# A delta-rule attention and mixture-of-experts kernel: VectorE's order of expert steps, routing, statistics by tile, and the last batch's tail with rounded down products

## The chip, the cores and the metric

The kernel runs on one core of a Trainium2 chip. The metric is the device time of one execution in microseconds (us), as the median of several runs. The core's engines work beside each other, each with its own list of instructions, and meet at semaphores: TensorE (PE; its weight loads are listed as PEld), VectorE (DVE), ScalarE (ACT), GpSimd (POOL) and SyncE (SP), which issues most DMA transfers.

## The reference, cut to what matters

Input x is 4 batches of 512 tokens with 256 channels. Per batch:

```
q, k, v = silu(short_conv(x @ Wq)), silu(short_conv(x @ Wk)), silu(short_conv(x @ Wv))   # 8 heads of 32
q, k = l2norm(q), l2norm(k);  beta = sigmoid(x @ Wb)
o = delta_rule(q, k, v, beta)              # a recurrence over the tokens, state 32x32 per head
x1 = x + (o * rsqrt(mean(o*o) + eps) * norm_w) @ Wo
x2 = layernorm(x1)
probs = softmax(x2 @ Wr)                   # 8 experts
w, idx = top_k(probs, 2);  w = w / sum(w)
y = sum over e of combine[e] * ((silu(x2 @ Wg[e]) * (x2 @ Wu[e])) @ Wd[e])      # inner width 176
out = layernorm(x2 + y)
```

## The kernel before, in words

The delta rule is computed in 16 chunks of 32 tokens (`NC`), for two halves of the channels (`HG`). Each chunk needs the inverse of a 32x32 triangular system; VectorE computes all of them at once, one system per partition (`invert_small`, `invert_level`, `halves_of_8`, `invert_large`, lines 940 to 1043), and ends with the transpose of L1043, for which TensorE waits with `TT_done` before it can `solve` (L399). Then follow the recurrence over the chunks, the outputs, their norm (`take_output`, `roots`, `normalise_o`), the output projection (`out_projection`, L465), the sum with x (`add_x`, L1159), the first layer norm, the transposes of x2 and the router (`shift_logits`, `route`, L1195 to L1233).

The experts of batch m run as steps n = 0 to 38 (`experts(m, n)` on TensorE L513, ScalarE L647, VectorE L1235). A step is one expert of one tile of 128 tokens: TensorE multiplies x2 by gate and up weights in three rounded (`F32R`) products of 352 columns for each half of the channels (`three`, L329), ScalarE writes `sg` (silu) and `uc` (scaled by the routing weight `cw`), and VectorE multiplies two experts' results into `h` at every odd step (L1244). `h` (128 x 1408) is transposed on TensorE in chunks of 4, 4 and 3 blocks (`transposes`, L494, into `ph`), copied by ScalarE into `hT` (L664), and multiplied with the down weights in full float32 (`down`, L503, L510). `TRANSPOSE_AT` and `DOWN_AT` say at which step modulo 8 each chunk comes: transposes of tile t at steps 8t + 6, 8t + 9 and 8t + 11, down projections at 8t + 8, 8t + 11 and 8t + 13. At 8t + 14 VectorE adds the tile's result to x2 and takes its statistics (L1248, L1250).

Every engine's order is written out by hand in its `body(b, prepares, step)`. Steps 0 and 1 of batch b close the body of b. Steps 2 to 15 of batch b - 1 run during the inversion of batch b: TensorE does them in one row (L530), and VectorE distributes them over the stages of `invert_large` by the table `AT_STAGE` (L215): the k-th call of its `step()` runs `AT_STAGE[k]` steps. Further steps lie in the solve, the recurrence and behind it; steps 32 to 38 follow the output projection. The last batch has no successor: its steps 2 to 38 are a tail of their own, and then `output_norm` (L1183) and one store of 512 KB. Batches 0 to 2 prepare the next batch beside the recurrence (`prepares`); the last does not. Semaphores on VectorE's own results go through `Own`: `own(ins)` counts, `own.wait()` waits for all counted.

`HELD = 8` buffers of `sg` and `uc` bound how far ScalarE can run ahead of VectorE. The wait in `transposes` for `h_done` makes TensorE depend on VectorE's `h`.

## Time and profile before

| what | us |
|---|---|
| median of 3 runs (lowest, highest) | 589.3 (589.07, 593.31) |
| the profiled execution: its time | 590.17 |
| the profiled execution: its span | 588.4 |
| TensorE busy, share of the span | 437.2 (74%) |
| TensorE weight loads busy | 384.3 (65%) |
| VectorE busy | 395.6 (67%) |
| ScalarE busy | 214.9 (37%) |

Times in the profile count from the start of the span. The batches' bodies end near 169, 293, 419 and 523 us, and the tail runs from there to 588.4. A busy TensorE is not TensorE at its peak, since matmuls overlap and their ends are modelled: start-to-start distances say more than durations. A float32 matmul leaves two records, a rounded one leaves one. The clock that TensorE was granted is 1.00 at 2.4 GHz and 0.50 at 1.2 GHz.

### The profile page before, as it was taken

How to read it: one execution, taken by the hardware profiler on the slowest of the kernel's cores; microseconds unless marked ns; L12 is line 12 of the kernel's file. 1: busy time of each engine (PE TensorE's matmuls, PEld its weight loads, DVE VectorE, ACT ScalarE, POOL GpSimd, SP SyncE). 2: the span in 40 equal slices, each digit the busy share in tenths (PEclk: the TensorE clock that was granted, in tenths of full speed). 3: DMA queues.
4: the chain of work that ended last, by engine and by line, in shares of the span. 5: the costliest groups of instructions: out<-in, count | busy, mean ns of one | idle time of the engine just before them, and what ended most of it. 6: DMA issues, size and time to landing. Idle time of an engine off the chain costs nothing.

```text
span 588.4 us, 17705 instructions
## 1 busy us (share of the span) xinstructions
PE 437.2 (74%) x7928; PEld 384.3 (65%) x7928; DVE 395.6 (67%) x900; ACT 214.9 (37%) x489; POOL 41.1 (7%) x44
## 2 busy tenths in 40 slices
PE   4514078337498886899597959898797978879993
PEld 3314066226397765788596748797796857779993
DVE  3897976877988366968879576698684334662223
ACT  3802224601154255332352364242442423244441
POOL 2401002201000022000000040010000000000000
PEclk9955579756789796999887988999697999969998
DMA  9140000010000001100000101000002000000001
GB/s 269 36 135 4 0 3 3 12 63 4 0 0 1 4 3 37 38 4 2 0 1 1 41 2 37 3 2 2 0 1 74 4 2 4 1 12 25 1 1 36
DMA packets 14827, 12.82 MB, mean 22 GB/s; under 512 B 2080, under 2 KB 14752, under 8 KB 14752
## 3 DMA queue, kind: packets, MB, share of 16 engines
q1 hardware_dynamic: 13200, 11.67, 6.3%
q8 instruction: 62, 1.02, 0.7%
q10 hardware_dynamic: 1552, 0.03, 0.2%
q14 instruction: 13, 0.11, 0.1%
HBM read 9.60 MB, written 2.10 MB: 20 GB/s over the span
## 4 chain that ended last, share of the span: by engine, by line
PE 56%; DVE 32%; issue 6%; ACT 5%; DMA 1%; ACTq 0%; DVEq 0%
PE pa L339 16%; PE py L510 10%; PE pg L331 9%; PE pg L333 7%; PE pg L332 7%; DVE big L245 3%; PE ph L500 3%; DVE tok L909 2%; PE pa L475 2%; DVE h L1244 2%; DVE systems L1040 1%; DVE flipped L1043 1%; ACT v_prods L576 1%; DVE systems L1094 1%; DVE ss L881 1%
## 5 line engine op out<-in xcount | busy, mean ns | idle before, releaser
L331 PE MATMUL pg<-gu_hi,x2T_hi 128*128 128x352 f32 x256 | 99.6, 389 | 10.8 <-ACT uc L656 10.8
L332 PE MATMUL pg<-gu_lo,x2T_hi 128*128 128x352 f32 x256 | 88.3, 345 | 0.0
L333 PE MATMUL pg<-gu_hi,x2T_lo 128*128 128x352 f32 x256 | 88.2, 344 | 0.0
L653 ACT ACTIVATE sg<-pg 128x176 f32<-128x176 f32 x128 | 40.6, 317 | 125.3 <-PE pg L333 125.2
L510 PE MATMUL py<-wd_all,hT 128*128 128x256 f32 x352 | 86.2, 389 | 0.0
L1244 DVE TENSOR_TENSOR h<-sg,uc 128x352 f32<-128x352 f32 x64 | 35.3, 553 | 63.5 <-ACT uc L656 63.5
L510 PEld LDWEIGHTS py<-wd_all,hT 128*128 128x128 f32 x352 | 67.2, 197 | 8.0 <-issue 0.2
L331 PEld LDWEIGHTS pg<-gu_hi,x2T_hi 128*128 128x128 f32 x256 | 52.7, 206 | 15.0 <-ACT uc L656 12.2
L656 ACT ACTIVATE uc<-pg,cw 128x176 f32<-128x176 f32 x128 | 51.6, 403 | 8.5 <-DVE cw L1232 8.5
L332 PEld LDWEIGHTS pg<-gu_lo,x2T_hi 128*128 128x128 f32 x256 | 53.0, 207 | 0.6
L333 PEld LDWEIGHTS pg<-gu_hi,x2T_lo 128*128 128x128 f32 x256 | 52.7, 206 | 0.0
L339 PE MATMUL pa<-R,flipped 32*32 32x64 f32 x1024 | 22.5, 261 | 32.5 <-DVE flipped L1043 32.5
L339 PE MATMUL pa<-systems,zb 32*32 32x32 f32 x896 | 20.6, 213 | 34.2 <-DVE systems L1094 27.5
L339 PEld LDWEIGHTS pa<-R,flipped 32*32 32x32 f32 x1024 | 21.0, 137 | 35.1 <-issue 35.1
L339 PEld LDWEIGHTS pa<-systems,zb 32*32 32x32 f32 x896 | 14.1, 119 | 44.6 <-DVE systems L1094 31.2
L741 POOL TENSOR_TENSOR y<-y,v_prods 128x511 f32<-128x511 f32 (+2 forms) x24 | 27.6, 1150 | 211.9 <-ACT v_prods L576 210.6
L868 DVE SCALAR_TENSOR_TENSOR y<-pg,taps,y 128x511 f32<-128x511 f32 (+2 forms) x36 | 26.9, 748 | 22.2 <-ACT y L570 21.4
L339 PEld LDWEIGHTS pa<-R,tok 32*32 32x32 f32 x2048 | 30.0, 105 | 9.6 <-issue 9.6
L339 PE MATMUL pa<-R,tok 32*32 32x64 f32 x2048 | 33.7, 215 | 2.4 <-issue 2.3
L664 ACT ACTIVATE hT<-ph 128x512 f32<-128x512 f32 (+1 forms) x48 | 27.1, 564 | 20.5 <-PE ph L500 20.5
L500 PE MATMUL ph<-ident,h 128*128 128x128 f32 x176 | 27.2, 273 | 4.0 <-ACT hT L664 3.0
L617 ACT ACTIVATE R<-pa 128x512 f32<-128x512 f32 x16 | 9.6, 598 | 48.6 <-PE pa L339 48.6
(199 smaller groups left out, 757.1 us busy)
## 6 DMA issues: line engine op xcount, KB each, us to landing
y<-in_L_attn_hidden_states SPq DMA_DIRECT2D x8, 512.0 KB, 3.8
out_x<-x SPq DMA_DIRECT2D x4, 512.0 KB, 2.9
wd_all<-in_L_ffn_Wd SPq DMA_DIRECT2D x1, 1408.0 KB, 7.7
h<-in_L_ffn_Wg SPq DMA_DIRECT2D x2, 176.0 KB, 5.2
h<-in_L_ffn_Wu SPq DMA_DIRECT2D x2, 176.0 KB, 5.3
sg<-in_L_ffn_Wg SPq DMA_DIRECT2D x2, 176.0 KB, 5.4
sg<-in_L_ffn_Wu SPq DMA_DIRECT2D x2, 176.0 KB, 5.2
uc<-in_L_ffn_Wg SPq DMA_DIRECT2D x2, 176.0 KB, 5.5
```

What stands on the lines that cost most here:

```text
L331: pe.matmul(dst, a_hi, b_hi, start=first, stop=False)
L332: pe.matmul(dst, a_hi, b_lo, start=False, stop=False)
L333: return pe.matmul(dst, a_lo, b_hi, start=False, stop=last)
L339: ins = pe.matmul(dst[rows], left[rows, g * C:g * C + C], right[rows], start=True, stop=True)
L500: last = pe.transpose(ph[:, (f - f0) * P:(f - f0 + 1) * P], h[:, f * P:(f + 1) * P], ident[:])
L510: last = pe.matmul(py[:, 0:D], hT[:, at, f - f0, :], wd_all[:, f, :], start=f == 0, stop=f == FT - 1)
L653: act.activation(sg[:, n % HELD, :], pg[e % 2][:, 0:I], ACT.Silu)
L656: act.activation(uc[:, n % HELD, :], pg[e % 2][:, I:2 * I], ACT.Copy, scale=cw[:, m % 2, t, e:e + 1]).then_inc(s["gated"], 1)
L664: act.activation(hT[:, k % 2, 0:f1 - f0, :], ph[:, 0:(f1 - f0) * P].rearrange("p (f n) -> p f n", n=P), ACT.Copy).then_inc(s["hT_done"], 1)
L741: pool.tensor_tensor(at, at, v_product(b, hg, shift)[:, 0:T - shift], ALU.add).then_inc(s["v_added"], 1)
L868: ins = dve.scalar_tensor_tensor(at, proj_bank(b, TILES.index((j, hg)))[:, 0:T - shift], taps[:, j, hg, TAPS - 1 - shift:TAPS - shift], at ...
L1244: dve.tensor_tensor(h[:, (e - 1) * I:(e + 1) * I], g2, u2, ALU.mult).then_inc(s["h_done"], 1)
```

## The change

- VectorE's steps inside the inversion come later: `AT_STAGE` is 0, 2, 0, 2, 2, 2, 2, 2, 2, with a ninth call behind the transpose of L1043. The reductions of the first half of `invert_level` become one.
- The routing ranks the logits instead of the normalised probabilities, drops the softmax's sum, reciprocal and product, and waits for the exponential only where it needs it.
- The squares of the output and their sums are taken by halves, each behind its half of the output; the statistics of x1 follow each tile's sum.
- The transposes due at step 33 of every batch are issued at step 32, ahead of the down projection of that step.
- In the last batch the down projection of tiles 0 to 2 is three rounded products: ScalarE rounds the down weights into the homes of the projection weights (free by then), VectorE computes the rest behind the last route, and for each chunk of transposed `h` ScalarE writes the rounded part and VectorE the rest. The buffer `ph` is free again only when VectorE has read it too.
- In the last batch the output norm and the store are done tile by tile, at steps 14, 22, 30 and 38.

```diff
-DVE_PREPARE, DVE_INVERT, DVE_MIX, DVE_OUT = 10, 42, 63, 16
+DVE_PREPARE, DVE_INVERT, DVE_MIX, DVE_OUT = 10, 39, 62, 16
...
+        hT_hi, hT_lo = (a[:, 0, :, :].rearrange("p k (f n) -> p k f n", n=P) for a in (x2T_hi, x2T_lo))
...
+        DOWN_SPANS = [(0, 6), (6, 10), (10, FT)]
+        def in_parts(m, t):
+            return m is LAST and t < TT - 1
...
-        AT_STAGE = [2, 2, 2, 2, 2, 1, 1, 2]
+        AT_STAGE = [0, 2, 0, 2, 2, 2, 2, 2, 2]
...
+            def store_tile(t):
+                sp.wait_ge(s["out_ok"], LAST + t + 1)
+                sp.dma_start(out[LAST, t * P:(t + 1) * P, :], x2[:, LAST % 2, t, :]).then_inc(s["st_out"], 16)
...
@@ TensorE, transposes and down
+                    if m is LAST:
+                        pe.wait_ge(s["hT_lo_done"], min(NHT * t + j, NHT * (TT - 1)))
...
+                if in_parts(m, t):
+                    pe.wait_ge(s["wd_lo_done"], len(DOWN_SPANS))
+                    pe.wait_ge(s["hT_lo_done"], NHT * t + j + 1)
                 for f in range(f0, f1):
+                    if in_parts(m, t):
+                        last = three(py[:, 0:D], hT_hi[:, at, f - f0, :], hT_lo[:, at, f - f0, :], wd_part(0, f), wd_part(1, f), f == 0, f == FT - 1)
...
@@ TensorE, experts
-                if due(TRANSPOSE_AT, n):
-                    transposes(m, *due(TRANSPOSE_AT, n))
+                turned = n + 1 if n == TT * E else n
+                if due(TRANSPOSE_AT, turned) and n != TT * E + 1:
+                    transposes(m, *due(TRANSPOSE_AT, turned))
...
@@ ScalarE
+            def square_o(b, part):
+                act.wait_ge(s["otok_done"], HG * b + part + 1)
+                n = slice(part * T, (part + 1) * T)
+                act.activation(sqo[:, n], otok[:, n], ACT.Square).then_inc(s["sqo_done"], 1)
...
                 take_solved(b, step, prepares)
+                if b is LAST:
+                    for i, (f0, f1) in enumerate(DOWN_SPANS):
+                        act.activation(down_homes[0][i][:, 0:(f1 - f0) * D], wd_all[:, f0:f1, :].rearrange("p f n -> p (f n)"), ACT.Copy).then_inc(s["wd_hi_done"], 1)
...
@@ VectorE
+                    if half == 0:
+                        own_i(dve.tensor_reduce(Y[:, 0:pairs * size * size], prod[:, 0:pairs * size ** 3].rearrange("p (n j) -> p n j", j=size), AX.X, ALU.add))
...
+            def down_low():
+                for i, (f0, f1) in enumerate(DOWN_SPANS):
+                    dve.wait_ge(s["wd_hi_done"], i + 1)
+                    n = slice(0, (f1 - f0) * D)
+                    dve.tensor_tensor(down_homes[1][i][:, n], wd_all[:, f0:f1, :].rearrange("p f n -> p (f n)"), wide(down_homes[0][i][:, n]), ALU.subtract).then_inc(s["wd_lo_done"], 1)
...
@@ VectorE, take_output: behind the sum of each half
+                    dve.wait_ge(s["sqo_done"], HG * b + hg + 1)
+                    own(dve.tensor_reduce(so[:, gs], blocks(sqo)[:, gs, :], AX.X, ALU.add))
...
@@ VectorE, add_x: for each tile
+                    own(dve.tensor_tensor(x1[:, t, :], pa[:, t, 0:D], xres[:, t, :], ALU.add))
+                    own.wait()
+                    own(dve.bn_stats(stats[:, 2 * TT + t, :], x1[:, t, :]))
...
+            def output_tile(t):
+                at = LAST % 2 * TT + t
+                dve.wait_ge(s["stats_done"], TT * LAST + t + 1)
+                normalisers(own_y, slice(at, at + 1))
+                tile = x2[:, LAST % 2, t, :]
+                dve.tensor_scalar(tile, tile, mv[:, at, 0:1], ln_r[:, at:at + 1], ALU.subtract, ALU.mult).then_inc(s["out_ok"], 1)
...
@@ VectorE, route
-                dve.wait_ge(s["exp_done"], b + 1)
-                own(dve.tensor_reduce(row[:, 1, :], pr[:], AX.X, ALU.add))
-                own.wait()
-                own(dve.reciprocal(row[:, 2, :], row[:, 1, :]))
-                own.wait()
-                own(dve.tensor_tensor(pr[:], pr[:], row[:, 2, :].unsqueeze(2).broadcast_to(k3), ALU.mult))
-                own.wait()
-                mine, other = pr[:].unsqueeze(3).broadcast_to(k4), pr[:].unsqueeze(2).broadcast_to(k4)
+                mine, other = lg2[:].unsqueeze(3).broadcast_to(k4), lg2[:].unsqueeze(2).broadcast_to(k4)
...
+                dve.wait_ge(s["exp_done"], b + 1)
                 own(dve.scalar_tensor_tensor(rank[:], rank[:], TOP - 0.5, pr[:], ALU.is_lt, ALU.mult))
...
@@ VectorE, experts, behind the product h of the step
+                if m is LAST and due(TRANSPOSE_AT, n - 1) and in_parts(m, due(TRANSPOSE_AT, n - 1)[0]):
+                    t, j = due(TRANSPOSE_AT, n - 1)
+                    f0, f1 = HT_CHUNKS[j]
+                    k = NHT * t + j
+                    dve.wait_ge(s["hT_done"], NHT * TT * m + k + 1)
+                    turned = ph[:, 0:(f1 - f0) * P].rearrange("p (f n) -> p f n", n=P)
+                    dve.tensor_tensor(hT_lo[:, k % 2, 0:f1 - f0, :], turned, wide(hT_hi[:, k % 2, 0:f1 - f0, :]), ALU.subtract).then_inc(s["hT_lo_done"], 1)
...
@@ VectorE, body
                 invert_large(b, within_inversion)
                 assert own_i.n == DVE_INVERT, own_i.n
+                within_inversion()
                 take_solved(b, step, prepares)
...
                 route(b)
+                if b is LAST:
+                    down_low()
                 steps(lambda n: experts(b, n), 0, EARLY)
...
             for n in range(EARLY, STEPS):
                 experts(B - 1, n)
-            output_norm(B - 1)
+                if n % E == 6 and n > E:
+                    output_tile(n // E - 1)
```

## Rows read from the trace of the kernel before

**Rows 1.** The page's part 4: chain of waits, share by engine

```profile
PE 56%; DVE 32%; issue 6%; ACT 5%; DMA 1%; ACTq 0%; DVEq 0%
```

**Rows 2.** Waits by pair: engine line waited for: total us, times, longest us

```profile
PE pa L339 <- DVE flipped L1043: 32.5, 4, 20.2
...
PE pg L331 <- ACT uc L656: 10.8, 4, 4.7
```

**Rows 3.** Windows: busy us of each engine, then PEclk (granted clock), DMA share, GB/s

```profile
192.90:198.90 6.00, 5.99 (x138) 5.12 (x140) 0.00 (x0) 1.19 (x2) 0.00 (x0) 0.55 0.01 3
...
293.05:297.50 4.45, 4.45 (x16) 4.45 (x17) 1.78 (x3) 2.57 (x8) 0.00 (x0) 0.53 0.00 0
```

**Rows 4.** Timeline of DVE, inversion of batch 1: start us, us, what [idle before]

```profile
169.56 1.29 DVE L853 TENSOR_TENSOR xT_lo<-pa,xT_hi 128x512 fp32r<-128x512 f32 x2
...
171.91 0.39 DVE L1022 COPY XT<-systems 128x256 f32<-128x256 f32 x1
...
179.62 0.53 DVE L1244 TENSOR_TENSOR h<-sg,uc 128x352 f32<-128x352 f32 x1 [0.79 <-ACT uc L656]
...
189.65 0.41 DVE L1248 TENSOR_TENSOR x<-py,x 128x256 f32<-128x256 f32 x1
...
190.87 1.90 DVE L1043 STREAM_TRANSPOSE flipped<-systems 128x1024 f32<-128x1024 f32 x1
```

**Rows 5.** Timeline of PE at the start of batch 1's solve

```profile
192.91 3.63 PE L339 MATMUL pa<-R,flipped 32*32 32x64 f32 x128 [4.10 <-DVE flipped L1043]
...
198.31 0.39 PE L332 MATMUL pg<-xT_lo,wb_hi 128*128 128x512 f32 x1
198.54 0.40 PE L333 MATMUL pg<-xT_hi,wb_lo 128*128 128x512 f32 x1
198.86 1.99 PE L339 MATMUL pa<-R,flipped 32*32 32x64 f32 x128
```

**Rows 6.** Timeline of DVE in the first route, and of PE behind it

```profile
164.41 0.19 DVE L1209 TENSOR_REDUCE routing<-routing 128x4 f32<-128x32 f32 x1 [0.29 <-ACT routing L645]
...
165.07 0.43 DVE L1217 TENSOR_TENSOR routing<-routing 128x256 f32<-128x256 f32 x1
...
168.59 0.43 PE L331 MATMUL pg<-gu_hi,x2T_hi 128*128 128x352 f32 x1 [0.36 <-ACT uc L656]
```

**Rows 7.** Timeline of DVE and of PE at the end of batch 3's body

```profile
507.57 1.41 DVE L1174 BATCH_NORM_STATS2 stats<-y 128x6 f32<-128x256 f32 x4
...
509.92 0.55 PE L500 MATMUL ph<-ident,h 128*128 128x128 f32 x3 [0.75 <-ACT hT L664]
```

**Rows 8.** Timeline of ACT, DVE and PE around the output norm of batch 3

```profile
494.31 1.06 ACT L634 ACTIVATE big<-zb 128x1024 f32<-128x1024 f32 x1 [2.69 <-DVE zb L1139]
...
495.40 1.22 DVE L1145 TENSOR_REDUCE ss<-big 128x32 f32<-128x1024 f32 x1 [1.12 <-ACT big L634]
...
501.96 0.63 PE L500 MATMUL ph<-ident,h 128*128 128x128 f32 x4 [1.01 <-DVE h L1244]
```

**Rows 9.** Chain of waits in the tail (start us, us, what), and DVE there

```profile
544.69 0.44 PE ph L500 x4
...
545.93 0.16 PE pg L333
...
547.05 1.73 PE py L510 x8
...
547.02 0.53 DVE L1244 TENSOR_TENSOR h<-sg,uc 128x352 f32<-128x352 f32 x1 [2.37 <-ACT uc L656]
```

**Rows 10.** Timeline of DVE at the end, and the page's part 6 (median us)

```profile
581.05 0.17 DVE L831 TENSOR_TENSOR mv<-stats 128x4 f32<-128x4 f32 x1
...
583.73 1.38 DVE L846 TENSOR_SCALAR x<-x,mv,ln_r 128x256 f32<-128x256 f32 x4
...
out_x<-x SPq DMA_DIRECT2D x4, 512.0 KB, 2.9
```

**Rows 11.** Timeline of PE at batch 0's output projection

```profile
144.14 5.12 PE L475 MATMUL pa<-wo_all,zb 128*128 128x256 f32 x16 [2.47 <-DVE systems L938]
```

More of the change, by code:

```diff
@@ L136, in build, with wd_part @@
         hT = sb("hT", [P, 2, 4, P])
+        down_homes = [[a[:].rearrange("p " + " ".join(names) + " -> p (" + " ".join(names) + ")") for a, names in ((w, "kjn"), (xT, "kt"), (wb_, "kn"))]
+                      for w, xT, wb_ in ((w_hi, xT_hi, wb_hi), (w_lo, xT_lo, wb_lo))]
+        DOWN_SPANS = [(0, 6), (6, 10), (10, FT)]
+        def wd_part(part, f):
+            i = next(i for i, (f0, f1) in enumerate(DOWN_SPANS) if f < f1)
+            return down_homes[part][i][:, (f - DOWN_SPANS[i][0]) * D:(f - DOWN_SPANS[i][0] + 1) * D]
+        def in_parts(m, t):
+            return m is LAST and t < TT - 1
         xin = y[:, 0, :].rearrange("p (t n) -> p t n", t=TT)
@@ L312, in _ @@
                 store(b - 1)
-            store(B - 1)
-            sp.wait_ge(s["st_out"], 16 * B)
+            for t in range(TT):
+                store_tile(t)
+            sp.wait_ge(s["st_out"], 16 * (LAST + TT))
         def normalise_k(eng, b):
@@ L663, in experts @@
                     act.wait_ge(s["hT_ready"], NHT * TT * m + k + 1)
[L664 removed]
+                    turned = hT_hi if in_parts(m, t) else hT
+                    act.activation(turned[:, k % 2, 0:f1 - f0, :], ph[:, 0:(f1 - f0) * P].rearrange("p (f n) -> p f n", n=P), ACT.Copy).then_inc(s["hT_done"], 1)
             def blocks_of_beta(ap):
@@ L984, in invert_level @@
                     own_i.wait()
-                    for k in range(pairs):
-                        lo, mid, end = 2 * k * size, (2 * k + 1) * size, (2 * k + 2) * size
-                        o3 = Y3(k, size) if half == 0 else X3[:, mid:end, lo:mid]
-                        own_i(dve.tensor_reduce(o3, cube(prod, k * size ** 3, size, size, size), AX.X, ALU.add))
+                    if half == 0:
+                        own_i(dve.tensor_reduce(Y[:, 0:pairs * size * size], prod[:, 0:pairs * size ** 3].rearrange("p (n j) -> p n j", j=size), AX.X, ALU.add))
+                    else:
+                        for k in range(pairs):
+                            lo, mid, end = 2 * k * size, (2 * k + 1) * size, (2 * k + 2) * size
+                            own_i(dve.tensor_reduce(X3[:, mid:end, lo:mid], cube(prod, k * size ** 3, size, size, size), AX.X, ALU.add))
             def halves_of_8(b):
@@ L1162, in add_x @@
                     dve.wait_ge(s["wo_ready"], TT * b + t + 1)
-                    ins = dve.tensor_tensor(x1[:, t, :], pa[:, t, 0:D], xres[:, t, :], ALU.add)
-                    if t == TT - 1:
-                        ins.then_inc(s["x1_done"], 1)
-                    else:
-                        own(ins)
+                    own(dve.tensor_tensor(x1[:, t, :], pa[:, t, 0:D], xres[:, t, :], ALU.add))
+                    own.wait()
+                    own(dve.bn_stats(stats[:, 2 * TT + t, :], x1[:, t, :]))
             def layer_norm(b):
-                own.wait()
-                dve.wait_ge(s["x1_done"], b + 1)
-                for t in range(TT):
-                    own(dve.bn_stats(stats[:, 2 * TT + t, :], x1[:, t, :]))
                 own.wait()
```

18 lines of the change are left out of this document (7 added, 11 removed).

## The prediction

> **What bounds the kernel now.** I read the page's chain of waits first, then the waits by engine, then the timeline of each engine around the longest waits, and the granted clock by windows. The chain is 56% TensorE and 32% VectorE [rows 1]: most of the time TensorE is the bound, and the rest is hand-overs in which it stands still for VectorE. Two hand-overs return in every batch. TensorE waits for the transposed inverse (`flipped`, L1043): 32.5 us in four waits, the longest 20.2 in batch 0, where no expert work runs beside it [rows 2], so (32.5 - 20.2)/3 = 4.1 us each in batches 1 to 3. And it waits for the first gated expert of a batch: 10.8 us in four [rows 2]. After the first sort of wait the granted clock is at its lower level, 1.2 GHz, for the next 6 us [rows 3]. In the tail, from 523 us, TensorE has no gaps: expert products, transposes and down projections follow each other.
>
> The sum is made against the profiled execution: span 588.4, its time 590.2 us. The median shown is 589.3, 0.9 lower; I carry the savings over to the median.
>
> **1. The order of expert steps in the inversion (AT_STAGE), batches 1 to 3.** Before, from L1022 (171.91) to the end of L1043 (190.87 + 1.90 = 192.77) VectorE takes 20.86 us [rows 4]. In this are six `h` products, two waits for `uc` (0.79 and 0.71, the first shown), and the add and statistics of a finished tile (0.79 from start 189.65 to the next `h`) [rows 4]. After: the `h` of step 3 moves behind the first long product, the one of step 15 and the tile's add behind the transpose. Still six `h` products lie inside, but no tile add, and both waits go because each `h` comes later than its `uc`: 20.86 - 1.50 - 0.79 = 18.6 us. L1022 also no longer waits for step 3: it follows the second of the two `xT_lo` (169.56 + 1.29 = 170.8), which itself comes about 1.0 earlier by part 3, so it starts at 169.8 and the transpose ends at 188.4. TensorE ends its 16th expert at 192.91 - 4.10 = 188.8 [rows 5], less 0.36 (part 3) = 188.4. A dead heat in batch 1. In batches 2 and 3 TensorE begins those steps at the low clock [rows 3], VectorE has about 1 us in hand, and TensorE is last. Do the later `h` products starve anybody? The first transposes (step 6, 173.6 before) need `h` of step 3, which now ends near 172.9; the ones of step 9 need step 5, due 176.7 against 178.6; ScalarE's ring of eight tiles never gets short. So the gain is the wait: 3 x 4.1 = **12.3 us**. Bounds: 4 where VectorE stays last by some 3 us, 12.3 where TensorE is last; I take the upper, by the count above.
>
> **2. The clock behind that wait.** The first 128 small matmuls of the solve take 3.63 us, the next 128, at full clock, 1.99, and 1.92 from their first start to what follows: 1.7 lost. Between the two, from 196.5 to 198.86, lie six 512-column matmuls, 2.4 us; the last of them start 0.23 apart at full clock (198.31, 198.54) [rows 5], 1.4 for six: 1.0 lost. Batch 3 has an expert step in that place and loses the same. In windows of 1 us the clock is 1.00 until 191 and falls in the fourth microsecond of the wait; if TensorE does not stand, nothing there lowers it. TensorE is the bound through the rest of the solve, so this reaches the end: 3 x 2.7 = **8.1 us**. Bounds 0 and 8.1; I take 8.1, as in the expert steps ahead, which have no gap, the clock stays up.
>
> **3. Routing.** Three small operations go (L1209 at 164.41 until L1217 at 165.07: 0.66), and L1217 no longer waits for the exponential (164.03 to 164.41: 0.38) [rows 6]: the weights `cw` are ready 1.04 earlier. In batch 0 TensorE stood only 0.36 [rows 6], as the transposes of x fill the time; the other three share the rest, 10.4 [rows 2]; the shortest, 2.5 in batch 3, is above 1.04. 0.36 + 3 x 1.04 = **3.5 us**. Bounds 3.5 and, if the clock after the shorter wait comes back earlier, 8.0: the 4.45 us at half clock [rows 3] could shrink by a third or more. I take 3.5.
>
> **4. End of a batch.** Moving the second transposes of the last tile ahead of its first down projection hides ScalarE's copy: the 0.75 wait [rows 7] and two sequence gaps go, 0.9. VectorE's side: the four statistics behind the last sum (1.41 us for four [rows 7]) are interleaved with the adds. Each pair with its own wait costs 0.79, as the tile's add and statistics do [rows 4], so where the adds are paced by TensorE 0.9 is saved. The later one counts: batch 1, where VectorE comes late to the first add, 0.6; batches 2 and 3 0.9 each: **2.4 us**. In batch 0 all sums are ready, and interleaving costs 0.3, which the merged reductions of L988 (two per level, about 0.15 each) give back: 0.
>
> **5. Squares by halves.** In batches 0 to 2 the Gram products on TensorE end later than this chain; the gain is 0 and costs nothing. In batch 3 nothing covers it: square 1.06 and reduction 1.22 [rows 8] are halved behind the last half, 1.05 off, and TensorE's wait of 1.01 for `h` [rows 8] goes: **1.0 us**. ScalarE's new copies of the down weights (2,816 elements, some 2.9 us by 1.06 for 1,024 [rows 8]) fall into its gap of 3.4 us behind the solve of batch 3; without it they would hold the recurrence's expert steps by as much. VectorE's low parts (some 3.2 us, 1,024 elements in about 1.2) come behind the route of batch 3 while TensorE runs seven expert steps; `h` of step 3 is ready 0.3 before its transposes: 0.
>
> **6. The tail.** A chunk of four down products takes 1.73 us (two passes recorded each) [rows 9], so 11 take 4.75. Three rounded products of 256 columns each: 352 columns start 0.16 apart [rows 9] and 512 0.23 apart [rows 5], on that line 256 columns take 0.118; transposes of 128 columns start 0.11 apart (4 in 0.44 [rows 9]), which is the floor that the weight load sets. 33 x 0.118 = 3.9: 0.86 less per tile, three tiles 2.6 less. Bounds 0.11 (3.4 less) and 0.16 (1.6 more); I take the line, since the two ends are measured on the same kind of product. Against it stands a new wait. VectorE's subtraction for the first chunk of a tile is queued behind `h` of step 7. That `h` starts 0.8 after the end of step 7 on TensorE (547.02 against 545.93 + 0.16 = 546.09, 0.9 in this tile, 0.7 in the first) [rows 9], plus 0.44, plus 0.69 for 512 columns (half of 1.29 for two [rows 4]): ready 1.97 after, while TensorE wants it 0.96 after. It stands 0.9 to 1.0. In tiles 1 and 2 the output norm of the tile before now stands ahead of that `h`: 2.68 of small operations (581.05 to 583.73 [rows 10]) and one write, so `h` comes 0.8 later and TensorE stands 1.8. Sum of waits 0.9 + 2 x 1.8 = 4.6. The other two chunks have expert steps to cover their subtraction. So the products gain 2.6 and cost 4.6: 2.0 lost.
>
> At the very end: part 4's 0.9 to 1.05; three of four writes (1.38 for four, 0.41 for one [rows 10]): 1.0; and a store of 128 instead of 512 KB, which lands after 2.9 us [rows 10]. 384 KB less at the 350 GB/s this store reached is 1.1; bounds 0 and 1.1, I take 0.9. Together 2.9 gained; net **0.9 us** gained.
>
> For a store the Trainium skill (DMA: Bandwidth & Descriptors, section on the anatomy of one DMA) gives about 2.0 us fixed plus bytes over 436 GB/s, as an estimate 3.2 and 2.3 us for the two sizes. By that the store saves 0.9; the row's 2.9 is a little below its 3.2.
>
> Sum: 12.3 + 8.1 + 3.5 + 2.4 + 1.0 + 0.9 = 28.2. 590.2 - 28.2 = 562.0 in a profiled execution, 589.3 - 28.2 = **561.1 us** for the median.
>
> **Rivals.** (A) The clock is not won back: something else in the hand-over (the dead heat of part 1, or the wait for `R`) keeps TensorE partly idle, and it starts the solve at the lower level as now. Against it: no row shows a fall while TensorE is busy. 561.1 + 8.1 = 569.2.
>
> (B) The tail pays more: the short weight loads bound the products at 0.16 (33 x 3 x 0.042 = 4.2), and the clock falls after some of the three new waits. A wait of 2.47 us before 144.14 [rows 11] was followed by 3 us at half clock, which cost 1.5; those of 0.75 and 1.01 [rows 7, 8] were not. Three such are 4.5. Together 561.1 + 4.2 + 4.5 = 569.8. For it: 1.8 lies between 1.01 and 2.47. Of frequent short idle spells the Trainium skill (TensorE: Matmul & The Clock Gate, section on a second HAM failure mode) says that they can make the clock swing between its levels even where each is short. By that rule (B) holds in its second half.
>
> (C) The shorter wait at the router gives the clock back sooner at the end of bodies 1 to 3: up to 1.5 each, 561.1 - 4.5 = 556.6.
>
> (D) Slower: the three new waits put the clock low and it stays there through the tail. From 529 to 573 us TensorE works 44 us at full clock; at half the clock the same work takes up to twice as long: up to 44 us, 561.1 + 44 = 605. It outweighs all gains once 28 of the 44 us are spent at the low level. Against it: the low stretches that began with a wait lasted some 4 to 6 us of dense work [rows 3].
>
> (E) The reordering does not decouple: VectorE still ends last by 3 us each (8 lost), the clock stays low (8.1), and the tail costs (B)'s 8.7: 586, within 1% of before.
>
> **How the numbers follow.** Forecast 0.60 (its own range 558.5 to 564), A 0.14, B 0.12, C 0.10, D 0.02, E 0.02. The range for 8 in 10: 557 to 570, from C to B. About 1% is what a measurement of this kernel can tell from no change; by the cases: faster 0.96, same 0.02, slower 0.02.
>
> **What would show it.** TensorE's wait for L1043 in batches 1 to 3 below 0.5 us each and the first 128 solve matmuls near 1.92 instead of 3.63; `cw` 1.04 earlier after the logits; no 0.75 wait between the last tile's transposes; TensorE waits in the tail of about 0.9, 1.8, 1.8 us for a subtraction by VectorE; rounded down products 0.12 apart; 1 write and a 128 KB store at the end. Wrong would be: a 4 us wait that remains in the inversion (part 1), a granted clock of 0.5 in the first 6 us of the solve (part 2), waits of TensorE for `h` before step 12, or low clock between 530 and 550 us.

## The result, and the profile after

| | before | after |
|---|---|---|
| median of 4 runs, us | 589.18 (586.75 to 593.31) | 571.27 (567.92 to 571.95) |
| ratio to before | 1 | 0.9678, 95% interval 0.9611 to 0.9744 |
| profiled execution, us | 590.17, span 588.4 | 571.95, span 570.2 |

Faster by 17.9 us. Forecast were 28.2 us and a time of 561.1; 571.27 lies above the range of 557 to 570. The ratios here and below compare fast runs with fast runs; a run over 1.5% above the fastest of its kernel counts as slow, as two of the four of `h_first` do. Where the 10 us went is read by cutting both profiles at the same four events of each batch: VectorE's first subtraction into `x2T_lo`, the write of the weights `cw`, TensorE's first product of the solve, and the end of the span.

| stretch | before | after | difference | forecast |
|---|---|---|---|---|
| start to `x2T_lo` of batch 0 | 158.2 | 160.5 | +2.3 | 0 |
| `x2T_lo` to `cw`, four batches | 38.0 | 33.9 | -4.2 | -3.5 |
| `cw` to the start of the solve, batches 1 to 3 | 79.1 | 66.2 | -12.9 | -12.3 |
| solve to `x2T_lo`, batches 1 and 2 | 177.6 | 170.5 | -7.1 | -6.9 |
| solve to `x2T_lo`, batch 3 | 69.6 | 70.2 | +0.6 | -4.6 |
| `cw` of batch 3 to the end | 66.0 | 69.0 | +3.1 | -0.9 |

(The forecast of the fourth and fifth row is 2.7 for the clock in each batch, with 0.6, 0.9 and 0.9 for the end of a batch, and 1.0 for the squares in batch 3. The differences are taken before rounding; they sum to the 18.2 between the spans.) Three rows came near the forecast: the second, third and fourth. The first, fifth and sixth fell short of it by 2.3, 5.2 and 4.0 us.

TensorE's waits of the changed kernel, total, times and longest:

```profile
PE pa L357 <- DVE flipped L1078: 20.2, 1, 20.2
...
PE pg L349 <- ACT uc L684: 5.4, 3, 2.6
PE py L349 <- DVE x2T_lo L1286: 4.9, 3, 1.9
```

The 32.5 us in four waits of [rows 2] are now 20.2 in one: only batch 0's is left. The start of the solve in the changed kernel, timeline of TensorE in batches 1 and 3:

```profile
190.37 0.32 PE L351 MATMUL pg<-gu_hi,x2T_lo 128*128 128x352 f32 x1
190.78 1.99 PE L357 MATMUL pa<-R,flipped 32*32 32x64 f32 x128
192.70 0.50 PE L349 MATMUL pg<-xT_hi,wb_hi 128*128 128x512 f32 x1
...
424.22 1.99 PE L357 MATMUL pa<-R,flipped 32*32 32x64 f32 x128
```

Where [rows 5] have 3.63 us and a wait of 4.10, stand 1.99 and a quarter of a microsecond. In windows of the same length as [rows 3], the one at the start of the solve is at full clock, and the one behind the router at 0.66 instead of 0.53:

```profile
284.90:289.35 4.45, 3.85 (x15) 3.85 (x16) 3.44 (x6) 3.11 (x9) 0.00 (x0) 0.66 0.00 0
190.78:196.78 6.00, 6.00 (x265) 5.20 (x266) 1.77 (x4) 2.84 (x6) 0.00 (x0) 1.00 0.03 7
```

The tail is where the new waits are. Timeline of VectorE behind the last route, then of TensorE:

```profile
501.17 0.19 DVE L1267 TENSOR_TENSOR cw<-routing 128x32 f32<-128x32 f32 x1
501.28 1.75 DVE L1121 TENSOR_TENSOR w_lo<-wd_all,w_hi 128x1536 fp32r<-128x1536 f32 x1
502.94 1.22 DVE L1121 TENSOR_TENSOR xT_lo<-wd_all,xT_hi 128x1024 fp32r<-128x1024 f32 x1
504.08 0.42 DVE L1121 TENSOR_TENSOR wb_lo<-wd_all,wb_hi 128x256 fp32r<-128x256 f32 x1
504.41 0.52 DVE L1279 TENSOR_TENSOR h<-sg,uc 128x352 f32<-128x352 f32 x1
504.85 0.16 DVE L864 TENSOR_TENSOR mv<-stats 128x4 f32<-128x4 f32 x1
...
507.52 1.38 DVE L879 TENSOR_SCALAR x<-x,mv,ln_r 128x256 f32<-128x256 f32 x4
508.82 0.95 DVE L1279 TENSOR_TENSOR h<-sg,uc 128x352 f32<-128x352 f32 x2
```

```profile
501.85 0.43 PE L349 MATMUL pg<-gu_hi,x2T_hi 128*128 128x352 f32 x1 [0.74 <-ACT uc L684]
...
509.39 0.66 PE L520 MATMUL ph<-ident,h 128*128 128x128 f32 x4 [2.44 <-DVE h L1279]
...
512.97 0.36 PE L349 MATMUL py<-w_hi,x2T_hi 128*128 128x256 f32 x1 [0.99 <-DVE x2T_lo L1286]
513.17 0.28 PE L350 MATMUL py<-w_lo,x2T_hi 128*128 128x256 f32 x1
513.29 0.28 PE L351 MATMUL py<-w_hi,x2T_lo 128*128 128x256 f32 x1
...
528.03 0.36 PE L349 MATMUL py<-w_hi,x2T_hi 128*128 128x256 f32 x1 [1.94 <-DVE x2T_lo L1286]
...
529.53 0.42 PE L349 MATMUL py<-w_hi,x2T_hi 128*128 128x256 f32 x1
529.74 0.42 PE L350 MATMUL py<-w_lo,x2T_hi 128*128 128x256 f32 x1
...
544.60 0.36 PE L349 MATMUL py<-w_hi,x2T_hi 128*128 128x256 f32 x1 [1.95 <-DVE x2T_lo L1286]
```

The first `h` of the pair (steps 2 and 3) that the transposes need starts at 508.82, behind 3.3 us of low parts, an `h` and 4.0 us of output norm. TensorE had its seven expert steps done at 506.9 and stood 2.44 us. The rounded products start 0.12 us apart, as forecast; the three waits for the subtraction, 0.99, 1.94 and 1.95, are the forecast 0.9 to 1.0, 1.8 and 1.8. Behind the second and the third the distance grows to 0.21: the lower clock. Behind the wait of 0.99, and behind the longer one of 2.44, the clock stayed at 1.00. The windows, and the end of VectorE's timeline:

```profile
513.00:516.00 3.00, 3.00 (x23) 2.98 (x24) 0.00 (x0) 0.29 (x2) 0.00 (x0) 1.00 0.00 0
...
530.00:533.00 3.00, 3.00 (x16) 2.93 (x16) 0.06 (x1) 0.77 (x3) 0.00 (x0) 0.65 0.00 0
...
545.00:548.00 3.00, 3.00 (x17) 3.00 (x16) 0.00 (x0) 0.00 (x0) 0.00 (x0) 0.63 0.00 0
```

```profile
567.69 0.41 DVE L1223 TENSOR_SCALAR x<-x,mv,ln_r 128x256 f32<-128x256 f32 x1
```

One write of 0.41 us stands where [rows 10] have 1.38; from its end (568.1) to the end of the span it is 2.1 us, against 588.4 - (583.73 + 1.38) = 3.3 before. The end gained 1.0 + 1.2, and the wait of 0.75 [rows 7] is gone. By the page's part 6 a store takes 1.7 us from issue to landing, where [rows 10] have 2.9:

```profile
out_x<-x SPq DMA_DIRECT2D x4, 128.0 KB, 1.7
```

So the smaller store saves 1.2 us, for the 0.9 of the prediction. The section of the Trainium skill that the prediction cites there (DMA: Bandwidth & Descriptors, on the anatomy of one DMA) has its formula for DMAs that GpSimd issues; these are issued by SyncE. Its estimate of 3.2 is near the 2.9 measured, its 2.3 is 0.6 above the 1.7.

### The profile page after: what moved, and what is told of

Read it like the earlier page. It is cut to its first block, busy times and chain, and to the rows that moved or that the text cites. A ratio compares the mean times of both kernels' runs of the same rounds, so it can differ in the third digit from the quotient of the medians.

```text
span 570.2 us, 17830 instructions
## 1 busy us (share of the span) xinstructions
PE 436.6 (77%) x7961; PEld 383.4 (67%) x7961; DVE 407.7 (71%) x940; ACT 217.9 (38%) x496; POOL 41.1 (7%) x44
## 4 chain that ended last, share of the span: by engine, by line
PE 58%; DVE 32%; issue 5%; ACT 4%; DMA 1%; ACTq 0%; DVEq 0%
PE pa L357 14%; PE py L536 10%; PE pg L349 9%; PE pg L351 7%; PE pg L350 7%; DVE y L901 3%; PE ph L520 3%; DVE big L258 2%; DVE tok L942 2%; PE pa L493 2%; DVE h L1279 1%; DVE systems L1135 1%; ACT y L597 1%; DVE ss L914 1%; ACT v_prods L603 1%
## 5 line engine op out<-in xcount | busy, mean ns | idle before, releaser
L536 PE MATMUL py<-wd_all,hT 128*128 128x256 f32 x286 | 72.6, 400 | 0.0
L536 PEld LDWEIGHTS py<-wd_all,hT 128*128 128x128 f32 x286 | 56.0, 202 | 6.7
L357 PE MATMUL pa<-systems,zb 32*32 32x32 f32 x896 | 21.4, 219 | 34.1 <-DVE systems L1135 28.2
L357 PE MATMUL pa<-R,flipped 32*32 32x64 f32 x1024 | 17.6, 227 | 20.3 <-DVE flipped L1078 20.2
L357 PEld LDWEIGHTS pa<-R,flipped 32*32 32x32 f32 x1024 | 16.2, 113 | 22.8 <-issue 22.8
L520 PE MATMUL ph<-ident,h 128*128 128x128 f32 x176 | 28.2, 280 | 2.6 <-DVE h L1279 2.4
L1135 DVE TENSOR_TENSOR systems<-pa,big 128x64 f32<-128x64 f32 x56 | 11.6, 207 | 24.0 <-PE pa L357 23.9
L693 ACT ACTIVATE hT<-ph 128x512 f32<-128x512 f32 (+1 forms) x39 | 22.0, 563 | 16.2 <-PE ph L520 16.2
```

The lines of the kernel that those rows point to most:

```text
L357: ins = pe.matmul(dst[rows], left[rows, g * C:g * C + C], right[rows], start=True, stop=True)
L520: last = pe.transpose(ph[:, (f - f0) * P:(f - f0 + 1) * P], h[:, f * P:(f + 1) * P], ident[:])
L536: last = pe.matmul(py[:, 0:D], hT[:, at, f - f0, :], wd_all[:, f, :], start=f == 0, stop=f == FT - 1)
L693: act.activation(turned[:, k % 2, 0:f1 - f0, :], ph[:, 0:(f1 - f0) * P].rearrange("p (f n) -> p f n", n=P), ACT.Copy).then_inc(s["hT_done" ...
```

## The experiments

Each run has the ratio to the kernel before, measured on the same chip. Times of different runs in us were not all taken on one chip (1 to 4 share one, the second profiles are from others), so ratios and stretches of the profile are what compares them. "Recurrence stretch" is from VectorE's transpose of the inverse of batch 3 to the first `x2T_lo`, "tail" from `cw` of batch 3 to the end of the span, both from the profile.

**1. The order of the steps alone.** The kernel before with this edit:

```diff
-        AT_STAGE = [2, 2, 2, 2, 2, 1, 1, 2]
+        AT_STAGE = [0, 2, 0, 2, 2, 2, 2, 2, 2]
...
                 assert own_i.n == DVE_INVERT, own_i.n
+                within_inversion()
```

> The kernel before with nothing but the order of the expert steps inside the inversion (AT_STAGE and the ninth call). Theory (terms 1 and 2 of the prediction): the three waits of 4.1 us and the 2.7 us of low clock behind each go, 20.4 us: about 569 us, ratio 0.965 to the kernel before. Rival: what is won is lost again where TensorE is later thinly busy and the clock falls in another place (batch 3's recurrence, 454 to 474 us in the changed kernel): 573 to 575 us, ratio 0.974.

Measured: 571.03 us, ratio 0.9696 (0.9634 to 0.9759), about 18 us of the 20.4. The waits are gone, 4.1 us each before [rows 2]:

```profile
PE pa L339 <- DVE flipped L1043: 20.6, 3, 20.3
```

The clock fell in batch 3's recurrence (low from 457 to 464 us), where the kernel before has 1.00. So the theory holds with a deduction of the rival's kind. From the solve to `x2T_lo`, batches 1 and 2 together take 171.6 us for 177.6: the clock behind the wait is worth 3.0 us in each, for the forecast 2.7.

**2. The opposite: the changed kernel with the old order.** The same lines, backwards.

> The changed kernel with the order of the expert steps put back (the old AT_STAGE, no ninth call); all else as changed. Theory: 20.4 us slower than the changed kernel, about 591 to 592 us, ratio to before 1.00: the rest of the change then gives next to nothing. Rival: the rest is worth the 7.8 us that the prediction gave it (terms 3 to 6) and the order only some 12: 583 us, ratio 0.99.

Measured: 585.53 us, ratio 0.993 (0.9897 to 0.9962): in between. All the rest of the change is worth 4 us, where the prediction had 7.8. TensorE's wait for `flipped` is 32.5 us in four again. Nearly the whole net gain of the change comes from the nine numbers of a list; the rest gains and loses. The wait for `h` in front of the first transposes of the tail is here 0.82 us, not 2.44:

```profile
523.36 0.66 PE L520 MATMUL ph<-ident,h 128*128 128x128 f32 x4 [0.82 <-DVE h L1279]
```

VectorE has that `h` ready 8.2 us after `cw` in both. Here TensorE comes 7.4 us after `cw`, since its clock is low behind the router; in the changed kernel it comes after 5.8.

**3. The tail with plain products.** In the changed kernel:

```diff
         def in_parts(m, t):
-            return m is LAST and t < TT - 1
+            return False
```

with the copies, the low parts and TensorE's waits for them taken out.

> The changed kernel, in whose last batch all four tiles are projected down by the plain product again: no copies and low parts of the down weights, no subtractions; output norm and store stay tile by tile. Theory from the trace of the changed kernel: the three waits for the subtraction (4.8 us), the two falls of the clock behind them (about 3.0) and most of the 2.4 us in which the first transposes wait for h of step 3 go, the products cost 2.6 more: 7 us faster than the changed kernel, 564 us, ratio to before 0.957. Rival: by the prediction's term the products with their waits lose only 2.0: 569 us. Second rival: the rounded products pay: slower than the changed kernel, 574 us.

Measured: 561.89 us, ratio 0.9527 (0.9457 to 0.9596). The tail takes 60.6 us instead of 69.0. It is faster than the changed kernel, by more than expected: the rounded products as placed, with their waits and the falls of the clock, cost some 8 us.

**4. VectorE's queue of the tail in another order.** The products stay rounded:

```diff
 experts(m, n):                      # the subtraction goes ahead of h, whose old place is left out here
+                if m is LAST and due(TRANSPOSE_AT, n - 1) and in_parts(...):
+                    ...
                 if t < TT and e % 2:
...
                 if b is LAST:
-                    down_low()
+                    down_low(0)
...
-            output_norm(B - 2)
-            own_y.begin(LAST)
+            down_low(1)
             for n in range(EARLY, STEPS):
                 experts(B - 1, n)
-                if n % E == 6 and n > E:
+                if n == 3:
+                    down_low(2)
+                if n == 10:
+                    output_norm(B - 2)
+                    own_y.begin(LAST)
+                if n % E == 7 and n > E or n == STEPS - 1:
                     output_tile(n // E - 1)
```

> The changed kernel with VectorE's queue of the tail in another order: the subtraction of a tile's first chunk ahead of h of step 7, the output norm of a tile behind it, the low parts of the down weights one by one behind route and h of steps 1 and 3, the output norm of batch 2 behind step 10. Theory: the wait of 2.4 us for h of step 3, the three waits of 4.8 in all and the two falls of the clock of 3.0 go: 10 us faster than the changed kernel, 561 us, ratio to before 0.952. Rival: only the waits themselves go and the clock falls anyway: 564 to 566 us.

Measured: 558.02 us, ratio 0.9487 (0.9412 to 0.9562); tail 58.5 us, 10.5 less than the changed kernel's, against 10.2 expected. The waits for `h` and for the first chunks' subtraction are gone. What is left is one wait for the last chunk of the first tile, which now stands behind the output norm of batch 2:

```profile
PE py L349 <- DVE x2T_lo L1277: 0.9, 1, 0.9
```

**5. Each half of that edit by itself.** `lo_first` has the subtraction and the tile's norm in the new order, `h_first` the low parts and the output norm of batch 2.

> The changed kernel with the first half of what tail_order does: the subtraction of a tile's first chunk ahead of h of step 7 and the output norm of a tile behind it; the low parts and the output norm of batch 2 stay where they were. Theory: the three waits for the subtraction (4.8 us) and the two falls of the clock behind them (3.0) go, the wait of 2.4 us for h of step 3 stays: 8 us faster than the changed kernel, 563 us; from the weights cw of batch 3 to the end 61 us instead of 69.0. Rival: the wait for h of step 3 alone makes the clock fall, or the falls come elsewhere: 65 us from cw to the end.

Measured: 562.06 us, ratio 0.9502 (0.9439 to 0.9565); tail 60.1. 8.9 us off where 8 were expected. By its waits the 2.4 us for `h` are still there:

```profile
PE ph L520 <- DVE h L1286: 2.7, 2, 2.4
```

> The changed kernel with the other half: the low parts one by one behind route and h of steps 1 and 3, the output norm of batch 2 behind step 10; the subtraction stays behind h of step 7. Theory: only the 2.4 us wait for h of step 3 goes, the three waits for the subtraction and the falls of the clock stay: 569 us; from cw of batch 3 to the end 66.6 us. Rival: with the wait for h the clock also falls differently: 64 us or less.

Measured: 568.71 us, ratio 0.955 (0.9451 to 0.965); tail 65.9, in a second profile (`h_first_again`, below) 68.2, against 66.6 expected and 69.0. (The median is of all four runs, the ratio of the two of 566.72 and 561.95.) The two profiles differ by what the clock does: behind the same two waits of 1.8 and 1.95 us it fell once in the first and twice in the second. Together the halves give 8.9 + 3.1 (or 0.8) for the 10.5 of the whole. The larger part is the waits for the subtraction with the clock behind them, not the one wait for `h`.

**6. What the products gain once nothing waits.** `tail_order` with plain products in all four tiles, and its queue:

> The kernel of the run tail_order with the plain products in all four tiles of the last batch: no copies, low parts or subtractions, the rest of the queue as there. Theory (the prediction's product term, 0.118 us for each of 33 products against 4.75 us for 11 plain ones, 0.86 a tile): 2.6 us slower than tail_order, some 560.6 us. Rival: the chain of copy and subtraction costs the products what they gain: the same time as tail_order within 1 us, or faster.

Measured: 562.77 us, ratio 0.9558 (0.9484 to 0.9633), whose interval overlaps that of `tail_order`; tail 61.4, against 58.5 and 59.2 in the two profiles of `tail_order`. That looks like the forecast 2.6, but half of it is the clock: behind the router it was low for some 4 us in this execution, so that TensorE began the first transposes 7.2 us after `cw` and not 5.6. From these transposes on, the clock is full in both until TensorE is done. Their rows in `f32_order` and in `tail_order`:

```profile
506.54 0.60 PE L518 MATMUL ph<-ident,h 128*128 128x128 f32 x4
```

```profile
499.60 0.60 PE L520 MATMUL ph<-ident,h 128*128 128x128 f32 x4
```

To the ends of the spans (560.8 and 552.5) it is 54.3 and 52.9 us. The rounded products gain 1.4 us, and 2.3 without the wait of 0.9 that is left.

**7. The squares in one piece.** `tail_order` with the square and reduction as before the change:

```diff
-            def square_o(b, part):
-                act.wait_ge(s["otok_done"], HG * b + part + 1)
+            def square_o(b):
+                act.wait_ge(s["otok_done"], HG * (b + 1))
```

> The kernel of the run tail_order with one square of 1,024 and one reduction in all batches instead of two halves. Theory (the prediction's term 5): 1.0 us slower in batch 3 alone, 559 us; TensorE waits about 1 us for h ahead of the transposes in front of the last output projection. Rival: the halves hold up VectorE's second addition in batches 0 to 2 and cost there: whole_squares is as fast or faster, 557 us.

Measured: 561.9 us, ratio 0.953 (0.9467 to 0.9593). TensorE's wait before the transposes is back, as [rows 8] have it:

```profile
PE ph L520 <- DVE h L1282: 1.0, 1, 1.0
```

Batch 0 reaches `x2T_lo` at 159.3, within what kernels with halves show (156.9 to 162.7), so the halves cost nothing that can be seen there. The total is less clear: the recurrence stretch was 3.1 us longer than in `tail_order`. The clock was low for longer in it (453 to 464 us against 449 to 457), which this edit doesn't explain.

**8. Is it the edit or the execution that lowers the clock?** By now the recurrence of batch 3 stood out. Neither profile of the kernel before shows a fall there; nearly every edited kernel does. First, both kernels once more, unedited.

> The kernel before once more, unedited, for a second profile of it. Theory (where the clock falls in thinly busy stretches differs from one execution to the next): the granted clock stands below 1 somewhere in batch 3's recurrence (about 475 to 490 us), or batch 0 up to the first x2T_lo ends at another time than 158.2 by over 1 us. Rival (the falls belong to the edit): batch 3's recurrence keeps the full clock and 158.2 comes back within 0.5 us.

587.79 us. First `x2T_lo` at 158.7, the recurrence again at full clock: the rival's forecast.

> The changed kernel once more, unedited, for a second profile. Theory (differs by execution): the second fall of the clock in batch 3's recurrence (467.6 to 474 us) is gone or elsewhere, and the first x2T_lo of batch 0 comes within 156.9 to 160.5 us but not at 160.5; the wait for h of step 3 (2.4 us) and the three waits for the subtraction (1.0, 1.9, 1.9) come back. Rival: everything comes back within 0.5 us.

569.95 us. First `x2T_lo` at 159.3, the second fall of the recurrence (467 to 474 us) gone, the first one there again, stretch 69.5 instead of 72.5. The wait for `h` came back with 2.43 us, those for the subtraction with 4.9 in all, and the tail with 69.0 us to a tenth. So what belongs to the kernel repeats, and a part of the clock does not.

> The kernel before with one more memset of 2,048 columns on VectorE in the head of batch 0, so that all that follows comes some 1 to 2 us later; nothing else is changed. Both profiles of the kernel before keep the full clock in batch 3's recurrence, all seven of edited kernels show a fall there. Theory (where the stretch lies in time decides): with the shift the clock falls there, the inverse of batch 3 to its first x2T_lo takes 74 us instead of 71.7 and 71.1. Rival (some edit decides): it stays at 1.00 and the stretch keeps 71 to 72 us.

591.23 us; all of batch 3 came 1.0 to 1.4 us later, the recurrence stayed at 1.00, the stretch took 71.9. A shift of that size does not bring the fall into this kernel.

> The kernel of the run tail_order, unedited, a second profile. If the execution decides where the clock falls: the stretch from the inverse of batch 3 to its first x2T_lo has some chance to come out at 67.2 to 67.7, and batch 0 ends at another time than 156.9. If the edit decides: 69.8 again. From cw of batch 3 to the end 58.5 us either way.

565.11 us against 554.23 in the first profile of the same kernel: batch 0 ended at 161.9 instead of 156.9, the recurrence took 70.8 instead of 69.8 and had its fall again, the tail 59.2 instead of 58.5.

> The kernel of the run h_first, unedited, a second profile. If the execution decides: a fall in batch 3's recurrence, that stretch 69 to 72.5 us. If the edit decides: no fall there, 67.7 again. From cw of batch 3 to the end 65.9 us either way.

574.51 us. A fall, 70.5 us, where the first profile (whose run of 570.92 was the highest of its four) had none and 67.7. The tail, for which 65.9 was expected either way, took 68.2 with its second fall. Windows of `h_first`, then of its second profile, in the same 9 us (the inverse of batch 3 began at 428.7 in the first, at 426.4 in the second):

```profile
459.00:462.00 3.00, 2.08 (x56) 1.59 (x54) 0.82 (x4) 2.23 (x5) 0.00 (x0) 1.00 0.00 0
462.00:465.00 3.00, 1.92 (x54) 1.65 (x55) 1.19 (x5) 0.24 (x1) 0.00 (x0) 1.00 0.02 5
465.00:468.00 3.00, 2.54 (x42) 1.82 (x40) 0.27 (x2) 0.61 (x2) 0.00 (x0) 1.00 0.00 0
```

```profile
459.00:462.00 3.00, 1.93 (x66) 1.22 (x64) 1.11 (x4) 0.61 (x2) 0.00 (x0) 0.50 0.00 0
462.00:465.00 3.00, 3.00 (x17) 2.79 (x10) 0.22 (x1) 0.62 (x2) 0.00 (x0) 0.50 0.02 5
465.00:468.00 3.00, 2.30 (x44) 1.55 (x45) 0.45 (x2) 0.00 (x0) 0.00 (x0) 0.90 0.00 0
```

The same kernel, with and without the fall. In the 3 us that led up to the fall TensorE was busy for 1.8 us, and for 1.7 in the same part of the work in the first profile. The edit alone doesn't decide, as far as one profile without a fall can show it; that profile is of a run 1.6% above the fastest of its kernel. The changed kernel's second profile says the same of its second fall.

**9. Are the gaps the cause?** First, expert steps earlier in the recurrence:

```diff
-            return SOLVE + 7 + c // 4 - 1 if c in (4, 8, 12) else None
+            return SOLVE + 7 + c // 4 if c in (2, 6, 10) else None
```

> The kernel of the run tail_order with the three expert steps in batch 3's recurrence behind its steps 2, 6 and 10 instead of 4, 8 and 12. Theory: the clock falls there because TensorE is thinly busy through the first four steps; with an expert step two earlier it stays up and 2.6 us come back: from the inverse of batch 3 to its first x2T_lo 67.2 us instead of 69.8, 556 us in all. Rival: the fall comes all the same, later in the recurrence: 69.5 us or more, no gain.

Measured: 563.13 us, ratio 0.9515 (0.9446 to 0.9584); stretch 71.4. The fall came later (454 to 458 us), and a second one followed (464 to 471) behind the last steps of the recurrence. The rival.

Then the gaps themselves were filled, in `tail_order` (`filled`) and in the changed kernel (`after_filled`). The transposes' result is never used.

```diff
                     last.then_inc(s["rec_done"], 1)
+                    if b is LAST and c < 12:
+                        if c == 1:
+                            pe.wait_ge(s["hT_done"], NHT * TT * (b - 1) + 7)
+                        for f in range(2):
+                            pe.transpose(ph[:, f * P:(f + 1) * P], ident[:], ident[:])
```

> The kernel of the run tail_order with two transposes of the identity into ph (their result is not used) behind each of the first eleven recurrence steps of batch 3, in TensorE's gaps of 0.35 us. Theory (the gaps let the clock fall): the clock stays at 1.00 through the recurrence, from the inverse of batch 3 to its first x2T_lo 67.2 to 68 us instead of 69.8; 555 to 556 us in all. Rival: the clock falls all the same and the transposes cost up to 0.1 us a step: 70 us or more in that stretch.

Measured: 556.8 us, ratio 0.941 (0.9355 to 0.9465); stretch 68.2, clock 1.00 throughout.

> The changed kernel, tail untouched, with the filling of the run filled: two transposes of the identity into ph (result not used) behind each of the first eleven recurrence steps of batch 3. Theory (gaps are the cause): the clock stays at 1.00 there, the stretch from the inverse of batch 3 to its first x2T_lo takes 68 to 68.5 us (72.5 and 69.5 in the changed kernel's two profiles), the whole about 568.5 us. Rival (luck): a fall in the recurrence, 70.5 us or more.

Measured: 568.36 us, ratio 0.9585 (0.9503 to 0.9666); stretch 68.3, clock 1.00. Its windows, beside the changed kernel's:

```profile
452.00:455.00 3.00, 2.59 (x58) 1.83 (x59) 1.43 (x5) 2.98 (x4) 0.00 (x0) 1.00 0.03 5
455.00:458.00 3.00, 2.77 (x60) 1.79 (x58) 1.11 (x4) 0.61 (x2) 0.00 (x0) 1.00 0.00 0
458.00:461.00 3.00, 3.00 (x32) 2.77 (x32) 0.23 (x1) 0.61 (x2) 0.00 (x0) 1.00 0.02 5
```

```profile
451.00:454.00 3.00, 1.46 (x65) 1.09 (x63) 1.64 (x5) 3.00 (x5) 0.00 (x0) 0.94 0.02 5
454.00:457.00 3.00, 2.60 (x38) 1.95 (x37) 0.65 (x3) 0.84 (x3) 0.00 (x0) 0.50 0.00 0
457.00:460.00 3.00, 2.33 (x37) 2.14 (x38) 0.72 (x4) 0.00 (x0) 0.00 (x0) 0.50 0.03 5
```

> The kernel of the run filled, unedited, a second profile. Theory: again no fall in batch 3's recurrence, that stretch 68.2 us within 0.5. Rival: a fall, 70.5 us or more.

558.9 us; stretch 68.0, clock 1.00. Three profiles of three with filled gaps keep the clock, against one of thirteen profiles of edited kernels without the filling. So work for TensorE in its gaps prevents the fall there. Whether the shorter gaps count or the larger share of busy time was not separated. `filled` has the lowest ratio of all; its interval overlaps that of `tail_order`, so between those two the median decides nothing and the stretch does.

## Why the prediction was wrong

**Terms 1 and 2 (order of the steps, the clock behind the wait): right.** The idle 4.1 us are gone in three batches, the dead heat of batch 1 came out at a quarter of a microsecond, and the solve starts at full clock (1.99 for 3.63). Order alone measured 18 us of 20.4. Rival A fell, and so did E. That the median, 571.3, lies near A's 569.2 and B's 569.8 is chance. (A reading of the prediction to correct: the clock fell 2.6 us into the wait that began at 188.8, in its third microsecond, not its fourth.)

**Term 3 (routing): right.** `cw` comes 1.0 us earlier in each batch. A part of rival C also came: the shorter wait in front of batch 3's first experts (0.74, where 2.5 stood) had low clock from 498 to 501 us ahead of it and full clock behind it, where the kernel before had the lower clock from 519 to 529.

**Term 4 (end of a batch): right in its sum** with the clock in batches 1 and 2, 7.1 for 6.9. By `stage_only` the clock's share is 6.0, which leaves 1.1 for the forecast 1.5. That is no sharp measure, as the changed kernel's second profile has 172.3 in this row for 170.5.

**Term 5 (squares): the 1.0 us is right**, by the wait that comes back without the halves. The copies of the down weights on ScalarE were hidden: without them (`f32_order`) the recurrence stretch takes the same 69.8 us as with them (`tail_order`). That batch 0 is 2.3 us longer is no cost of the halves: with no edit in that stretch (`stage_only`) it ended at 160.4, and one and the same kernel gave 156.9 and 161.9. The forecast took batch 0 as fixed; it isn't, and that is 2.3 of the shortfall.

**The step that failed in term 2, 5.2 us: the clock elsewhere in batch 3 was taken as given.** "No row shows a fall while TensorE is busy" stood against rival A and was read as if the rest of the batch was safe. In batch 3's recurrence TensorE is about half to two thirds busy, and the kernel before kept its clock there in three profiles out of three, without any guarantee: with most edits it falls. Filling the gaps keeps it up and gives 4.2 us back against the changed kernel's first profile, 1.2 against its second; the other 1.0 of the 5.2 is not placed. The trace of the kernel before had a warning: the clock is at its lower level in a part of the recurrences of batches 0, 1 and 2, and only batch 3's is without it. Windows of the kernel before in batch 1's recurrence:

```profile
222.00:225.00 3.00, 0.88 (x33) 0.65 (x35) 2.64 (x8) 2.63 (x3) 2.84 (x3) 0.52 0.02 5
225.00:228.00 3.00, 1.45 (x49) 1.12 (x50) 3.00 (x5) 2.01 (x3) 0.41 (x1) 0.50 0.00 0
```

TensorE is thinner there, busy 0.6 of the 3 us in front of them and 0.9 and 1.5 in them. Why the kernel before never fell in batch 3, and what picks one execution and not the next, stays open: a fall can be absent in one execution of a kernel and there in the next (`h_first`, 67.7 and 70.5), and a shift of about a microsecond did not bring it.

**Term 6 (tail), 4.0 us: two steps failed.** The sizes of the three waits and of the end were nearly right, those of the products a little too good (33 products took 4.1 us a tile, for 3.9; the end gained 2.2 and the wait of 0.75).

The first wrong step was "`h` of step 3 is ready 0.3 before its transposes: 0". VectorE needs 8.2 us from `cw` to that `h`: 3.3 of low parts, two `h` and 4.0 of output norm. TensorE came to the transposes 8.4 us after `cw` in the kernel before, at the lower clock, and comes 5.8 us after it in the changed kernel. So a slack of 0.2 to 0.3 is there at the low clock alone; the changed kernel had the full clock back sooner, and TensorE stood 2.44 us. The slack was worked out at one clock, and terms of the same prediction could change that clock. In `no_stage`, with a part of the low clock still there, the wait is 0.82.

The second was to price the three waits for the subtraction at their length alone. The clock fell behind the two of 1.9 us. This was half of rival B, to which the Trainium skill (TensorE: Matmul & The Clock Gate, section on a second HAM failure mode) spoke: frequent short idle spells can make the clock swing. The trace agrees that it can, but the length of the one wait, by which rival B was argued (1.8 lies between 1.01 and 2.47), does not decide. Over the six profiles with these waits (`after`, `after_again`, `after_filled`, `no_stage`, `h_first`, `h_first_again`) the clock fell behind 9 of 12 waits of 1.8 to 1.95 us, behind none of the six of 1.0, and behind none of the three of 2.4 for `h`. What picks the 9 stays open. Rival B's first half, the products at 0.16, fell. The changed kernel's windows of the two falls come first, then that of the second place in `after_filled`, where the same wait of 1.95 brought no fall, then the first 8 us of the tail, in the kernel before and in the changed one:

```profile
528.00:533.00 5.00, 4.96 (x26) 4.93 (x27) 0.06 (x1) 0.77 (x3) 0.00 (x0) 0.66 0.03 10
545.00:551.00 6.00, 6.00 (x33) 5.92 (x32) 1.22 (x2) 1.83 (x5) 0.00 (x0) 0.72 0.00 0
```

```profile
542.40:548.40 6.00, 6.00 (x44) 5.95 (x45) 1.30 (x3) 2.61 (x8) 0.00 (x0) 1.00 0.02 5
```

```profile
522.40:530.40 8.00, 7.28 (x28) 7.28 (x29) 4.71 (x23) 3.07 (x11) 0.00 (x0) 0.57 0.17 57
```

```profile
501.20:509.20 8.00, 5.11 (x30) 4.74 (x30) 7.58 (x26) 3.99 (x13) 0.00 (x0) 0.99 0.00 0
```

By the windows a fall costs at most 5 x 0.34 = 1.7 and 6 x 0.28 = 1.7 us. Directly, the time from the first transposes to the end is 60.8 us with both falls (both profiles of the changed kernel) and 59.3 with one (`after_filled`, `no_stage`): 1.5 a fall, as rival B had it. At the start of the tail the five expert steps in front of the transposes took 7.7 us at the clock of the kernel before and take 4.9 at full clock (`tail_order`). So 2.4 for `h`, 2.9 for the falls, 0.3 and 0.6 for the sizes of waits and products, less 0.2 at the end and 2.6 for the clock at the start, make 3.4 of the 4.0; I can't place the other 0.6.

So the tail as changed is a loss that `tail_order` turns into a gain with the same work: only VectorE's queue differs.

## What to carry to other kernels

When an operation for a new consumer is put on an in-order engine, ask what is queued ahead of it, and put it ahead of all whose consumer comes later: the subtraction behind one `h` and one norm cost 7.5 to 9 us in three tiles, and nothing once in front. Work a slack out at both levels of the clock, and price a wait of TensorE once without and once with a fall of the clock behind it. When a kernel's clock holds in a stretch where TensorE is half idle, count its fall as a cost that any edit may bring, and try a filling of unused work in the gaps where the engine waits anyway.

## What the runs showed of the hardware

The filling cost little: the stretch takes 68.0 to 68.3 us with it, and 67.7 in the one profile that kept its clock without it. In the timeline of TensorE in `filled`, the recurrence's step is still 0.68 us, as without the transposes (457.45 to 458.13 in `tail_order`):

```profile
450.44 0.33 PE L357 MATMUL pa<-systems,zb 32*32 32x32 f32 x16
450.70 0.44 PE L470 MATMUL ph<-ident 128*128 128x128 f32 x2
451.12 0.33 PE L357 MATMUL pa<-systems,zb 32*32 32x32 f32 x16
```

Executions of one kernel differ by up to 9 us on one chip (561.95 and 570.92 for `h_first`) and by 11 on two (554.23 and 565.11 for `tail_order`). In the profiles the difference is where the clock was low for longer: batch 0, the recurrence, the router, and the places behind the waits of the tail. With full clock a stretch repeats: from the first transposes of the tail to the end the four profiles of `tail_order`'s and `filled`'s kernels take 52.90 to 52.95 us. For edits worth 1 to 3 us, a stretch between two events of the profile in which the clock was the same says more than the median of four runs.
